# A three-layer interaction network: layer 0 from split products, and a different split of the product banks between two engines

### What is the reference?

```python
e = jnp.stack([tbl_0[ids[:, 0]], ..., tbl_38[ids[:, 38]]], axis=1)   # (512, 39, 16)
Xi = e
for W, b in ((W0, b0), (W1, b1), (W2, b2)):                          # W: (128, 39 * rows of Xi)
    Wr = W.reshape(H, 39, Fi)
    Xi = jnp.einsum('hjk,bjd,bkd->bhd', Wr, e, Xi) + b[None, :, None]
    res.append(Xi.sum(axis=2))
z = jnp.concatenate(res, axis=1)                                     # (512, 384)
h = jnp.concatenate([z, dense_ctx], axis=1)
h = jnp.maximum(h @ W_top1 + b_top1, 0.0)
h = jnp.maximum(h @ W_top2 + b_top2, 0.0)
y = h @ W_top3
```

### Which lines change?

Layer 0's weights and products are kept as head and tail in fp32r, and each product becomes three passes; ScalarE makes the head of a product and VectorE its tail. ScalarE takes banks 0, 2, 4, 6 and 8 (20 fields), VectorE the other five (19). `prod` has 22 rows in each buffer instead of 14, and GpSimd's additions become a loop of halvings. Layer 2 runs by chunks of 128 batch rows instead of halves of 256, the first three among the banks of tiles 18, 34 and 50, the last after the last tile. Buffers and the places of layer 0's steps among the banks are changed accordingly.

```diff
-ACT_BANKS = (2, 5, 8)
+ACT_BANKS = (0, 2, 4, 6, 8)
...
-Z_RING = 6
+Z_RING = 3
+H_RING = 4
...
-DVE_L0 = (15, 16, 17, 18, 25, 26, 27)
-PE_L0 = (18, 19, 21, 22, 28, 29, 30)
-ACT_X1, DVE_X1T, DVE_Z0 = 32, 34, 36
+DVE_Z = (7, 7, 8, 17, 17, 27, 27)
+ACT_ZH = (8, 8, 10, 18, 18, 28, 28)
+DVE_ZT = (9, 9, 16, 19, 19, 29, 29)
+PE_L0 = (12, 13, 19, 22, 23, 32, 33)
+ACT_X1, DVE_X1T, DVE_Z0 = 36, 37, 38
 
 PE_G, G_LAG = 6, 2
-BLK_OPS = {2: 2, 5: 1, 8: 1}
-L2_FIRST, L2_PER_BANK = (HALF_T + 1) * BANKS + 8, 5
+BLK_OPS = {0: 1, 2: 1, 4: 1, 6: 1, 8: 0}
...
+ADDS = (PROD - 1).bit_length() - 1
...
-        w0_tiles = sb("w0_tiles", [P, NT0, H])
+        w0_head = sb("w0_head", [P, NT0, H], F32R)
+        w0_tail = sb("w0_tail", [P, NT0, H], F32R)
...
-        g_sum = sb("g_sum", [P, NG, HALF_B])
+        g_sum = sb("g_sum", [P, NG, P])
...
+        z_head = sb("z_head", [P, H_RING, N], F32R)
+        z_tail = sb("z_tail", [P, H_RING, N], F32R)
...
-                nc.gpsimd.tensor_tensor(buf[:, 0:7], buf[:, 0:7], buf[:, 7:14], ALU.add).then_inc(pool_done, 1)
-                pool.wait_ge(pool_done, 3 * t + 1)
-                nc.gpsimd.tensor_tensor(buf[:, 0:3], buf[:, 0:3], buf[:, 3:6], ALU.add).then_inc(pool_done, 1)
-                pool.wait_ge(pool_done, 3 * t + 2)
-                nc.gpsimd.tensor_tensor(buf[:, 0:3:2], buf[:, 0:3:2], buf[:, 1:7:5], ALU.add).then_inc(pool_done, 1)
-                pool.wait_ge(pool_done, 3 * t + 3)
+                n, done = PROD, ADDS * t
+                while n > 2:
+                    half = n // 2
+                    nc.gpsimd.tensor_tensor(buf[:, 0:half], buf[:, 0:half], buf[:, n - half:n], ALU.add).then_inc(pool_done, 1)
+                    n, done = n - half, done + 1
+                    pool.wait_ge(pool_done, done)
-                nc.gpsimd.tensor_tensor(x2_p[:, t % X2_RING], buf[:, 0], buf[:, 2], ALU.add).then_inc(x2_made, 1)
+                nc.gpsimd.tensor_tensor(x2_p[:, t % X2_RING], buf[:, 0], buf[:, 1], ALU.add).then_inc(x2_made, 1)
...
                 n = NT0 * s + t
-                pe.wait_ge(z_ready, n + 1)
+                pe.wait_ge(zh_made, n + 1)
+                pe.wait_ge(zt_made, n + 1)
                 if t == 0:
                     wait(pe, z0_made, s)
                 r = l0_rows(t)
-                mm = pe.matmul(acc0[:], w0_tiles[0:r, t], z_ring[0:r, n % Z_RING], start=t == 0, stop=t == NT0 - 1)
+                head, tail = z_head[0:r, n % H_RING], z_tail[0:r, n % H_RING]
+                pe.matmul(acc0[:], w0_head[0:r, t], head, start=t == 0, stop=False)
+                pe.matmul(acc0[:], w0_head[0:r, t], tail, start=False, stop=False)
+                mm = pe.matmul(acc0[:], w0_tail[0:r, t], head, start=False, stop=t == NT0 - 1)
...
-            def l2_products(half, js):
+            def l2_products(c, js):
                 if js[0] == 0:
-                    pe.wait_ge(g_made, HALF_T * (half + 1))
+                    pe.wait_ge(g_made, TPC * (c + 1))
                 for j in js:
-                    mm = pe.matmul(z2_ps[:, half * HALF_B:(half + 1) * HALF_B], w2_tiles[:, j], g_sum[:, j, :],
+                    mm = pe.matmul(z2_ps[:, c * P:(c + 1) * P], w2_tiles[:, j], g_sum[:, j, :],
                                    start=j == 0, stop=j == NF - 1)
                 if js[-1] == NF - 1:
...
-                    first = (t * BANKS + k - L2_FIRST) * L2_PER_BANK
-                    if 0 <= first < NF:
-                        l2_products(0, range(first, min(first + L2_PER_BANK, NF)))
+                    first = (k - L2_FIRST) * L2_PER_BANK
+                    if t >= TPC and t % TPC == G_LAG and 0 <= first < NF:
+                        l2_products(t // TPC - 1, range(first, min(first + L2_PER_BANK, NF)))
...
+                if kind != "w2":
...
-                if n >= Z_RING:
-                    old_s, old_t = divmod(n - Z_RING, NT0)
-                    if old_t == NT0 - 1:
-                        dve.wait_ge(l0_summed, old_s + 1)
-                    else:
-                        dve.wait_ge(z_used, (NT0 - 1) * old_s + old_t + 1)
+                wait(dve, zt_made, n - Z_RING + 1)
                 r = l0_rows(t)
                 nc.vector.tensor_tensor(z_ring[0:r, n % Z_RING], rep[0:r, s % 2, 0], factors[0:r, :],
                                         ALU.mult).then_inc(z_ready, 1)
+
+            def z_tails(s, t):
+                n = NT0 * s + t
+
+                dve.wait_ge(zh_made, n + 1)
+                r = l0_rows(t)
+                nc.vector.tensor_tensor(z_tail[0:r, n % H_RING], z_ring[0:r, n % Z_RING],
+                                        z_head[0:r, n % H_RING].bitcast(F32), ALU.subtract).then_inc(zt_made, 1)
 
...
-            for t in range(NT0):
-                l0_products(0, t)
+            for t in range(NT0 + 1):
+                if t < NT0:
+                    l0_products(0, t)
+                if t > 0:
+                    z_tails(0, t - 1)
...
-                    l0_at = DVE_L0
                     if s + 1 < STEPS:
-                        if at in l0_at:
-                            l0_products(s + 1, l0_at.index(at))
+                        for i in range(NT0):
+                            if DVE_ZT[i] == at:
+                                z_tails(s + 1, i)
+                        for i in range(NT0):
+                            if DVE_Z[i] == at:
+                                l0_products(s + 1, i)
...
+
+            def z_heads(s, t):
+                n = NT0 * s + t
+                act.wait_ge(z_ready, n + 1)
+
+                if n >= H_RING:
+                    old_s, old_t = divmod(n - H_RING, NT0)
+                    if old_t == NT0 - 1:
+                        act.wait_ge(l0_summed, old_s + 1)
+                    else:
+                        act.wait_ge(z_used, (NT0 - 1) * old_s + old_t + 1)
+                r = l0_rows(t)
+                nc.scalar.activation(z_head[0:r, n % H_RING], z_ring[0:r, n % Z_RING], ACT.Copy).then_inc(zh_made, 1)
 
...
-                    if s + 1 < STEPS and g * BANKS + k == ACT_X1:
-                        x1_heads(s + 1)
+                    if s + 1 < STEPS:
+                        for j in range(NT0):
+                            if ACT_ZH[j] == g * BANKS + k:
+                                z_heads(s + 1, j)
+                        if g * BANKS + k == ACT_X1:
+                            x1_heads(s + 1)
```

More of the change, by code:

```diff
@@ L38 @@
 SLOTS = 4
-ACT_BANKS = (2, 5, 8)
+ACT_BANKS = (0, 2, 4, 6, 8)
 DVE_BANKS = tuple(k for k in range(BANKS) if k not in ACT_BANKS)
 LANES = 2
-HALF_T = TILES // 2
-HALF_B = B // 2
-Z_RING = 6
+Z_RING = 3
+H_RING = 4
 X2_RING = 4
@@ L54 @@
 EMB_AT, X0P_AT = 2, 6
-DVE_L0 = (15, 16, 17, 18, 25, 26, 27)
-PE_L0 = (18, 19, 21, 22, 28, 29, 30)
-ACT_X1, DVE_X1T, DVE_Z0 = 32, 34, 36
+DVE_Z = (7, 7, 8, 17, 17, 27, 27)
[3 more added lines that the diff above has]
+ACT_X1, DVE_X1T, DVE_Z0 = 36, 37, 38
 PE_G, G_LAG = 6, 2
-BLK_OPS = {2: 2, 5: 1, 8: 1}
-L2_FIRST, L2_PER_BANK = (HALF_T + 1) * BANKS + 8, 5
+BLK_OPS = {0: 1, 2: 1, 4: 1, 6: 1, 8: 0}
+L2_FIRST, L2_PER_BANK = 1, 6
 def fields(k):
@@ L118, in build @@
         b1_rows = sb("b1_rows", [P, H])
-        g_sum = sb("g_sum", [P, NG, HALF_B])
-        raw = g_sum[:].rearrange("p a b -> p (a b)")
-        w1_raw, w2_raw = raw[:, 0:NF * H], raw[:, NF * H:2 * NF * H]
+        g_sum = sb("g_sum", [P, NG, P])
+        w1_raw = g_sum[:].rearrange("p a b -> p (a b)")[:, 0:NF * H]
         rep = sb("rep", [P, 2, 1 + NT0, N])
         z_ring = sb("z_ring", [P, Z_RING, N])
-        z_flat = z_ring[:].rearrange("p r n -> p (r n)")
-        w0_raw = z_flat[:, 0:NF * NF]
-        w0_sym = z_flat[:, 2048:2048 + ND * NF].rearrange("p (d j) -> p d j", d=ND)
+        z_head = sb("z_head", [P, H_RING, N], F32R)
+        z_tail = sb("z_tail", [P, H_RING, N], F32R)
+        rep_flat = rep[:].rearrange("p q t n -> p (q t n)")
+        w2_raw = rep_flat[:, 0:NF * H]
+        w0_raw = rep_flat[:, NF * H:NF * H + NF * NF]
+        w0_sym = rep_flat[:, 7000:7000 + ND * NF].rearrange("p (d j) -> p d j", d=ND)
         x1_head = sb("x1_head", [P, 2, N], F32R)
@@ L169, in build @@
         emb_turned, x0_made, x0_turned, x0p_made = sem("emb_turned"), sem("x0_made"), sem("x0_turned"), sem("x0p_made")
-        z_ready, z_used, l0_summed = sem("z_ready"), sem("z_used"), sem("l0_summed")
+        z_ready, zh_made, zt_made, z_used, l0_summed = (sem("z_ready"), sem("zh_made"), sem("zt_made"), sem("z_used"),
+                                                        sem("l0_summed"))
         x1h_made, x1t_made, z0_made = sem("x1h_made"), sem("x1t_made"), sem("z0_made")
@@ L299, in turn_weights @@
                     pe.wait_ge(w_copied, old + 1)
-                    wait(pe, w_tailed, sum(x[0] == "w1" for x in turns[:old + 1]))
+                    wait(pe, w_tailed, sum(x[0] != "w2" for x in turns[:old + 1]))
                 rows = turn_rows(kind, a)
@@ L375, in _ @@
             pe.wait_ge(w_copied, len(turns))
```

(43 more changed lines are left out.)

### What did one profiled run look like?

One profiled execution on the slowest core, in us unless ns is written; L12 is line 12 of the kernel. 1 busy time (PEld: TensorE's weight loads), 2 busy tenths in 40 slices (PEclk: granted clock), 3 DMA queues, 4 the chain that ended last, 5 costly groups with the idle time before them and its releaser, 6 DMA issues.

```text
span 741.4 us, 10564 instructions
## 1 busy us (share of the span) xinstructions
PE 689.8 (93%) x2901; PEld 495.6 (67%) x2901; DVE 557.6 (75%) x1933; ACT 348.7 (47%) x1048; POOL 437.3 (59%) x416
## 2 busy tenths in 40 slices
PE   0609999999999999999999999999999999999998
PEld 0503767676767777767777877777777777778473
DVE  2302789898989898979896398989898989999300
ACT  0600537364646455555554155565555554556202
POOL 6777467574777887767778168544444453545400
PEclk9955999999999999999999999999999999999899
DMA  9101231121230303021212102103212113000000
GB/s 333 8 8 28 69 85 54 46 60 42 62 94 13 93 12 89 17 77 28 75 33 71 33 3 76 28 9 92 64 37 62 41 56 118 1 1 1 0 1 0
DMA packets 27717, 37.42 MB, mean 50 GB/s; under 512 B 9959, under 2 KB 13223, under 8 KB 27402
## 3 DMA queue, kind: packets, MB, share of 16 engines
q1 hardware_dynamic: 22234, 30.29, 14.1%
q0 software_dynamic: 4992, 1.29, 2.2%
q10 hardware_dynamic: 432, 5.18, 1.8%
HBM read 8.77 MB, written 0.00 MB: 12 GB/s over the span
## 4 chain that ended last, share of the span: by engine, by line
PE 80%; DVE 11%; POOL 5%; issue 3%; DMA 1%; ACT 0%; DVEq 0%; POOLq 0%; ACTq 0%
PE y_ps L346 18%; PE y_ps L348 16%; PE y_ps L347 16%; PE acc L330 14%; DVE prod L537 8%; POOL emb L259 5%; PE z_ps L362 5%; PE g_ps L355 4%; PE y_ps L428 2%; PE turn_x L313 2%; DVE x_tail L511 2%; PE y_ps L383 2%; DVE z L515 1%; PE turn_x L320 1%; DMA emb<-in_tbl,idx 1%
## 5 line engine op out<-in xcount | busy, mean ns | idle before, releaser
L537 DVE SCALAR_TENSOR_TENSOR prod<-y_ps,x_p,prod 128x128 f32<-128x128 f32 x1600 | 436.5, 341 | 64.4 <-PE y_ps L348 62.0
L635 ACT ACTIVATE prod<-y_ps,x_p 128x128 f32<-128x128 f32 x768 | 219.6, 369 | 280.3 <-PE y_ps L348 279.1
L346 PE MATMUL y_ps<-w_head,x_head 128*128 128x512 f32 (+1 forms) x640 | 307.2, 480 | 5.3 <-DVE prod L537 4.6
L269 POOL TENSOR_TENSOR prod<-prod 128x896 f32<-128x896 f32 x64 | 135.5, 2118 | 200.8 <-DVE prod L537 200.4
L348 PE MATMUL y_ps<-w_head,x_tail 128*128 128x512 f32 (+1 forms) x640 | 249.4, 390 | 0.0
L347 PE MATMUL y_ps<-w_tail,x_head 128*128 128x512 f32 (+1 forms) x640 | 248.7, 389 | 0.0
L259 POOL DMA_INDIRECT emb<-in_tbl,idx x156 | 156.3, 1002 | 44.6 <-issue 35.0
L346 PEld LDWEIGHTS y_ps<-w_head,x_head 128*128 128x128 f32 x640 | 120.2, 188 | 61.4 <-issue 19.3
L347 PEld LDWEIGHTS y_ps<-w_tail,x_head 128*128 128x128 f32 x640 | 120.7, 189 | 45.5 <-issue 23.3
L348 PEld LDWEIGHTS y_ps<-w_head,x_tail 128*128 128x128 f32 x640 | 120.3, 188 | 26.3
L330 PE MATMUL acc<-z_ring,w_tiles 117*128 117x512 f32 (+1 forms) x224 | 117.5, 609 | 0.0
(11 more groups left out here) (55 smaller groups left out, 287.0 us busy)
## 6 DMA issues: line engine op xcount, KB each, us to landing
rep<-x_sb SPq DMA_DIRECT2D x350, 78.0 KB
g_sum<-in_L_rec_W ACTq DMA_DIRECT2D x2, 2496.0 KB, 11.4
emb<-in_tbl,idx POOLq DMA_INDIRECT x156, 2.4
rep<-in_W_top SPq DMA_DIRECT2D x1, 768.0 KB, 4.7
z_ring<-in_L_rec_W SPq DMA_DIRECT2D x1, 760.5 KB, 12.4
rep<-in_W_top SPq DMA_DIRECT2D x1, 512.0 KB, 4.5
bias_top<-in_b_top SPq DMA_DIRECT2D x6, 0.5 KB
idx<-in_ids SPq DMA_DIRECT2D x1, 78.0 KB, 2.4
```

The costliest lines, as they stand in the source:

```text
L269: nc.gpsimd.tensor_tensor(buf[:, 0:7], buf[:, 0:7], buf[:, 7:14], ALU.add).then_inc(pool_done, 1)
L346: pe.matmul(dst, head, wh, start=True, stop=False)
L537: nc.vector.scalar_tensor_tensor(lane, src, x0_scalar(t, j), lane, ALU.mult, ALU.add).then_inc(dve_done, 1)
L635: nc.scalar.activation(prod[:, t % 2, i], y_ps[(t * BANKS + k) % SLOTS][:, m * H:(m + 1) * H], ACT.Copy, scale=x0_scalar(t, j)).then_inc(a ...
```

### How long did it take before?

| | before |
|---|---|
| median of 3 runs (lowest to highest) | 742.92 us (740.39 to 743.23) |
| profiled execution: its time / its span | 743.24 us / 741.4 us |
| TensorE busy | 689.8 us (93%) |
| VectorE busy | 557.6 us (75%) |
| GpSimd busy | 437.3 us (59%) |
| ScalarE busy | 348.7 us (47%) |
| TensorE busy, 106 to 152 us, 380 to 426 us, 640 to 686 us | 45.7 us of 46.0 in each |
| chain that ended last: PE, DVE, POOL | 80%, 11%, 5% |

### What did the forecast say?

TensorE was taken to bound the kernel where the change acts. The sum was 743 - 18 (layer 0) - 7 + 13 (layer 2) + 27 (waiting for GpSimd's sums) = 758 us, range 735 to 780.

### What happened to the run time?

The kernel now needs 14.3% more time.

The changed kernel takes 848.25 us (847.02 to 850.24, four runs) where the kernel before takes 742.98 us: 1.1426 times as long, with an interval of 1.1398 to 1.1454. That is 105 us more. The profiled execution took 849.36 us, its span is 847.6 us.

A forecast was written before the change was run, and what follows sets the result against it.

The forecast's parts named there:

- GpSimd's longer additions: On GpSimd, 22 product rows instead of 14: the halvings take 7.1 us a tile with gaps, where it was 4.4.
- GpSimd's pace: In tiles 10 to 37, with gathers, GpSimd needs 10.7 us a tile where TensorE needs about 9.4.
- the wait of the product buffers: At the two product buffers, tile t waits for the sum of t-2: about 30 us counted, 27 in the sum.
- Layer 0's gain of 18 us: On TensorE in layer 0, three fp32r passes save 0.16 us for each of 112 products, 18 us.
- Layer 2 in chunks of 128 batch rows instead of halves of 256: In layer 2, the exposed end shrinks by about 7 us; three chunks among the banks add about 13 us.
- ScalarE: ScalarE's load, near 36 us of a 38 us step, may add a little; no size was given.

### Why was the prediction wrong?

The prediction was 758 us, in a range of 735 to 780, for a kernel that takes 848.25. Its direction held, and its culprit, GpSimd's longer additions, was the right one; the way in which they cost time was not. Without the 27 us that it charged to them as GpSimd's pace its sum gives 731 us, a faster kernel, and this pace was worth about 6 us when it was taken away: that the direction came out is partly luck.

- **The main cause, for which the sum had no term.** VectorE's products and tails for layer 0 read two operands in SBUF. Such an operation that comes while GpSimd adds is held until the addition ends. The change made the longest addition 3.49 us instead of 2.12 on average and the additions of a tile 7.3 us instead of 4.4, and doubled VectorE's operations of that kind to 14 a step. It also put them where TensorE soon needs them, and far more of them now meet an addition: 126 of 219 overlap one, where it had been 11 of 107. With those operations reading one SBUF operand, at the same length and beside the same additions, the kernel took 777.41 us: 71 of the 105 us are this, with what it costs GpSimd and the clock. The Trainium skill states it in "SBUF — State Buffer", section "Who interferes with whom": a VectorE instruction with two SBUF inputs contends with a GpSimd instruction that reads SBUF, and the later one waits until the first ends. The trace agrees: such operations run from 0.67 to 3.96 us, and all that take over 0.8 us overlap an addition, while those with an operand in PSUM stay at 330 to 354 ns. Which of the two is the later one cannot always be read from the starts of the rows: the longest tail starts 0.2 us before its addition and ends 0.56 us after it.
- **The step that failed: the wait of the product buffers, 27 us.** With two buffers for the product rows, tile t cannot start until GpSimd has summed tile t-2, and the prediction charged the longer additions only there, as GpSimd's pace of 10.7 us a tile with gathers against TensorE's 9.4. The additions have about the forecast length (6.8 us without gaps by estimate, 7.3 measured), but they seldom set the pace: ScalarE and VectorE waited 12.6 us in all for the sums. With all additions cut to one row, and hardly an operation held up, the kernel took 771.81 us, 5.6 us less than with full additions and one SBUF operand. With the bank split alone that pace appears: ScalarE and VectorE waited 103 us for the sums, GpSimd is 24% of the chain that ended last, and the kernel took 786.21 us in its one execution, held-up products included. In the changed kernel TensorE had become slow for other reasons, and the pace presumably hid behind them. Whether it would come back with full additions, one SBUF operand and later places was not run. The working has slips beside this: 9.6 less 0.3 is 9.3 and not 9.4, and 28 tiles at 1.3 us are 36 us and not about 30.
- **A second term that was missing: the way of a product.** Product, head and tail now go through VectorE, ScalarE and VectorE before TensorE may start, and some of TensorE's places for layer 0 came too soon for that. With one-row additions, two banks more for four of the seven products took the time from 771.81 to 750.49 us, 21 us. With full additions the same move gained nothing (853.7 us).
- **What the sum left out: the clock.** In the changed kernel TensorE waited five times for 3 us or more between 60 and 800 us, and each time the next 4 us had a granted clock of 0.50 or 0.51 (1.2 GHz); after waits of about 2 us it lay anywhere between 0.50 and 1.00. By the mean clocks, 0.97 of 741 us before and 0.919 of 848 after, half-rate time grew by some 93 us; work of that length takes 46 us at the full clock, an upper bound, since TensorE idles in part of it. The kernel with one SBUF operand has a mean clock of 0.952 against 0.919, so part of its 71 us is this: between the two profiled executions TensorE's busy time fell by 28 us (719.9 to 691.6, the same 3169 instructions) and its idle time by 39.
- **Layer 0's gain of 18 us, from three fp32r passes in place of one fp32 product.** The passes have the forecast length: they start 0.23 us apart, 0.7 us for the three, where the fp32 product takes 0.86. But a gain on TensorE counts only while TensorE is not kept waiting. Even in the fastest variant, with one-row additions and later places (750.49 us), TensorE was busy 9.4 us less than before the change and idle 8.4 us before layer 0 and 15.6 us before banks, where it had been 0 and 5.3.
- **Layer 2 in chunks of 128 batch rows instead of halves of 256.** At the end 8.1 us were gained (7 forecast). The last chunk's 78 records took 8.97 us, so by estimate the three chunks among the banks cost 27 us against the first half's 17: 10 us more, 13 forecast.
- **ScalarE.** With 20 fields a tile it was said to add a little, and no more is seen: before the first pass of a bank TensorE idles 11.3 us on ScalarE's work, and before the change not at all.

So the 105 us are, run by run: 71 for the held-up operations with the clock they cost, 6 for GpSimd's pace, 21 for the places, and 7.5 that remain between 750.49 and 743 us. The shares hold for this order of taking things away; in another order they would differ, as the later places show. In the 7.5 the gain in TensorE's busy time is set off by the waits just named.

### What carries over to other kernels?

Before work goes to another engine, look which operations of VectorE read two SBUF operands and where GpSimd's operations lie in time: what was 680 ns here took as long as GpSimd's longest addition and more (3.96 us), with no idle time in the profile to give it away. So compare the longest with the median of a group. A chain over several engines that ends at an engine working in order needs room for its worst case, and a long wait of TensorE was paid again here in the clock after it. When a loss has several layers, take away the first and move the second in the same kernel: the later places brought 21 us without the hold-ups and nothing with them.

### What was not expected of the hardware?

A VectorE operation that is held up shows as busy, up to 3955 ns for one of 681, and not as waiting. GpSimd's additions pay as well: the same four take 6.5 us where VectorE makes no such operation (at 796 to 811 us) and 7.49 us beside three of them, and the longest, 3.24 us alone, takes up to 4.16. A VectorE reduction over one element, 512 results from one SBUF operand, takes 674 ns, as long as the two-operand form undisturbed, and is not held up.
